# Two graph-attention layers: transposing p1 and x1 on VectorE and through DRAM instead of on TensorE

### Which function is being tuned?

```python
def gat_layer(x, mask, W, a_src, a_dst, bias, concat):      # layer 0, twice
    xl = (x @ W).reshape(B, N, H, F)
    asrc = jnp.einsum('bnhf,hf->bnh', xl, a_src)
    adst = jnp.einsum('bnhf,hf->bnh', xl, a_dst)
    e = leaky_relu(asrc[:, :, None, :] + adst[:, None, :, :], 0.2)
    e = jnp.where(mask[..., None], e, -1e9)
    attn = softmax(e, axis=1)
    return jnp.einsum('bsdh,bshf->bdhf', attn, xl) (+ bias, heads joined)
h = elu(gat_layer(x, mask, W1, ...)); h = gat_layer(h, mask, W2, ...)
x = layernorm(x + h)                                         # this is x1
Wh = x @ W                                                   # layer 1
e = where(adj > 0, leaky(s_i[:, :, None] + s_j[:, None, :]), -9e15)
h_prime = einsum('bij,bjf->bif', softmax(e, axis=1), Wh)
out = layernorm(x + leaky(h_prime))
```

### What does the change do?

p1 and x1 no longer pass through TensorE. VectorE transposes each in 32 x 32 blocks, every block staying where it is (into z1's buffer and into `x1_blocks`), SP stores the 128 x 512 result in DRAM in one transfer, and four transfers read it back with the blocks in transposed places, each a run of 32 elements (128 bytes). The splits then read SBUF instead of PSUM, and the low parts of p1 and x1 are made on GpSimd instead of VectorE. Layer 0's second projection and all that follows it run one step later (134 steps instead of 133, one more ring buffer), and the order of the steps on all five engines is new. The score columns of the four heads leave in one transfer instead of four. The diff, cut to its core:

```diff
-    RING = 5
-    STEPS = B + 5
+    RING = 6
+    STEPS = B + 6
...
+        p1_n, p1_t = sb("p1_n", [P, H, N]), sb("p1_t", [P, H, N])
...
+        x1_blocks, x1_t = sb("x1_blocks", [P, D]), sb("x1_t", [P, D])
...
+        p1_d = nc.dram_tensor("p1_d", (2, N, H * N), F32, kind="Internal").ap()
+        x1_d = nc.dram_tensor("x1_d", (2, N, D), F32, kind="Internal").ap()
...
-                    for h in range(H):
-                        sp.dma_start(att1_d[c, h].rearrange("(b j) -> b j", b=4),
-                                     att1t[24 + h::32, :]).then_inc(col1_out[c], 16)
+                    sp.dma_start(att1_d[c].rearrange("b h j -> (b h) j"), att1t[0::8, :]).then_inc(col1_out[c], 16)
...
+            def blocks_out(g, r, made_s, in_s, blocks, dram, out_s):
+                c = r % 2
+                if live(g):
+                    wait(sp, made_s, g)
+                    wait_dma(sp, in_s, g - 2, c, 4)
+                    sp.dma_start(dram[c], blocks).then_inc(out_s[c], 16)
+
+            def blocks_back(g, r, out_s, hi_s, lo_s, dram, turned, in_s):
+                c = r % 2
+                if live(g):
+                    wait_dma(sp, out_s, g, c)
+                    wait(sp, hi_s, g - 1)
+                    wait(sp, lo_s, g - 1)
+                    for q in range(4):
+                        sp.dma_start(turned[32 * q:32 * q + 32, :].rearrange("i (k b j) -> i k b j", k=4, b=4),
+                                     dram[c].rearrange("(b i) (k q j) -> q i k b j", b=4, k=4, q=4)[q]
+                                     ).then_inc(in_s[c], 16)
+
+            def p1_blocks_out(g, r):
+                blocks_out(g, r, p1b_s, p1t_in, z1[:, :, :].rearrange("p h n -> p (h n)"), p1_d, p1_out)
+
+            def p1_blocks_back(g, r):
+                blocks_back(g, r, p1_out, p1_hi_s, p1_lo_s, p1_d, p1_t[:, :, :].rearrange("p h n -> p (h n)"), p1t_in)
+
+            def x1_blocks_out(g, r):
+                blocks_out(g, r, x1b_s, x1t_in, x1_blocks[:, :], x1_d, x1_out)
+
+            def x1_blocks_back(g, r):
+                blocks_back(g, r, x1_out, x1_hi_s, x1_lo_s, x1_d, x1_t[:, :], x1t_in)
...
-                columns2(i - 2, r - 2)
-                back2(i - 2, r - 2)
+                columns2(i - 3, r - 3)
+                back2(i - 3, r - 3)
+                x1_blocks_back(i - 4, r - 4)
+                p1_blocks_out(i - 1, r - 1)
+                columns1(i, r)
+                p1_blocks_back(i - 1, r - 1)
+                back1(i, r)
                 load_adj(i + 2, r + 2)
                 load_xt(i + 2, r + 2)
-                store_res(i - 5, r - 5)
-                columns1(i, r)
-                back1(i, r)
-                load_x(i, r)
+                load_x(i - 1, r - 1)
+                store_res(i - 6, r - 6)
                 if is_step(i, 0):
                     for u in PARTS3:
                         load_part(u)
-                columns3(i - 3, r - 3)
-                back3(i - 3, r - 3)
+                columns3(i - 4, r - 4)
+                back3(i - 4, r - 4)
+                x1_blocks_out(i - 3, r - 3)
...
-            def pt1(g):
-
-                if live(g):
-                    wait(pe, p1_n_s, g)
-                    wait(pe, x1_lo_s, g - 2)
-                    for k in range(H):
-                        mm = pe.transpose(score[:, k * N:(k + 1) * N], p1_n[:, k, :], ident[:, :])
-                    mm.then_inc(pt1_s, 1)
...
+                    wait(pe, ht_hi_s, g - 1, 2)
+                    wait(pe, ht_lo_s, g - 1, 2)
                     wait(pe, p1_hi_s, g)
                     wait(pe, xl_hi_s, g)
                     wait(pe, xl_lo_s, g)
-                    for half in range(2):
-                        for k in (2 * half, 2 * half + 1):
-                            for n, v in enumerate((xl_hi, xl_lo)):
-                                pe.matmul(heads[:, half, (k % 2) * F:(k % 2 + 1) * F], p1_hi[:, k, :],
-                                          v[:, k * F:(k + 1) * F], start=(k % 2 == 0 and n == 0), stop=False,
-                                          skip_group_check=True)
-                        if half == 0:
-                            wait(pe, p1_lo_s, g)
-                        for k in (2 * half, 2 * half + 1):
-                            mm = pe.matmul(heads[:, half, (k % 2) * F:(k % 2 + 1) * F], p1_lo[:, k, :],
-                                           xl_hi[:, k * F:(k + 1) * F], start=False, stop=(k % 2 == 1),
-                                           skip_group_check=True)
-                        mm.then_inc(av1_s, 1)
+                    for k in range(H):
+                        for n, v in enumerate((xl_hi, xl_lo)):
+                            pe.matmul(heads[:, k // 2, (k % 2) * F:(k % 2 + 1) * F], p1_hi[:, k, :],
+                                      v[:, k * F:(k + 1) * F], start=(k % 2 == 0 and n == 0), stop=False,
+                                      skip_group_check=True)
+                    wait(pe, p1_lo_s, g)
+                    for k in range(H):
+                        mm = pe.matmul(heads[:, k // 2, (k % 2) * F:(k % 2 + 1) * F], p1_lo[:, k, :],
+                                       xl_hi[:, k * F:(k + 1) * F], start=False, stop=(k % 2 == 1),
+                                       skip_group_check=True)
+                        if k % 2 == 1:
+                            mm.then_inc(av1_s, 1)
...
-            def x1t(g, r):
-
-                c = r % 2
-                if live(g):
-                    wait(pe, x1_s, g)
-                    for k in range(KT3):
-                        mm = pe.transpose(score[:, k * P:(k + 1) * P], x1[:, c, k * P:(k + 1) * P],
-                                          ident[:, :])
-                    mm.then_inc(x1t_s, 1)
...
-                xw1(i, r, [0])
-                x1t(i - 3, r - 3)
-                xw1(i, r, [1, 2])
-                pt1(i - 1)
-                xw1(i, r, [3])
-                av3(i - 4)
+                xw1(i, r, [0, 1])
+                ht(i - 2, 0)
+                xw1(i, r, [2, 3])
+                ht(i - 2, 1)
+                hw2(i - 2, [0, 1])
+                av3(i - 5)
+                xw3_high(i - 4, [0, 1])
+                pt2(i - 3)
+                xw3_high(i - 4, [2, 3])
+                xw3_low(i - 4)
+                av2(i - 3)
                 av1(i - 1)
-                xw3(i - 3, [0, 1, 2])
-                ht(i - 1, 0)
-                xw3(i - 3, [3])
-                pt2(i - 2)
-                ht(i - 1, 1)
-                hw2(i - 1, [0, 1])
-                av2(i - 2)
-                hw2(i - 1, [2, 3, 4, 5, 6, 7])
+                hw2(i - 2, [2, 3, 4, 5, 6, 7])
...
-            def p1_halves(g):
-                if live(g):
-                    wait(act, pt1_s, g)
+            def p1_halves(g, r):
+                if live(g):
+                    wait_dma(act, p1t_in, g, r, 4)
                     wait(act, av1_s, g - 1, 2)
-                    act.activation(p1_hi[:, :, :].rearrange("p a b -> p (a b)"), score[:, :],
-                                   ACT.Copy).then_inc(p1_hi_s, 1)
+                    act.activation(p1_hi[:, :, :], p1_t[:, :, :], ACT.Copy).then_inc(p1_hi_s, 1)
...
-                x2_halves(i - 2)
                 if is_step(i, 1):
                     attention_hi(PARTS2)
-                x1_halves(i - 3)
+                elu_exp(i - 2, 1)
+                leaky3(i - 5)
+                x2_halves(i - 3)
+                ht_halves(i - 2, 0)
+                exp3(i - 5)
+                x1_halves(i - 4, r - 4)
                 if is_step(i, 3):
                     attention_hi(PARTS3)
+                p3_halves(i - 5)
                 xt_halves(i + 1, r + 1)
-                leaky3(i - 4)
-                normalise3(i - 5, r - 5)
-                exp3(i - 4)
-                p3_halves(i - 4)
-                p1_halves(i - 1)
-                leaky2(i - 2)
-                exp2(i - 2)
-                leaky_out3(i - 4)
+                normalise3(i - 6, r - 6)
+                ht_halves(i - 2, 1)
+                leaky2(i - 3)
+                exp2(i - 3)
+                leaky_out3(i - 5)
+                p1_halves(i - 1, r - 1)
+                p2_halves(i - 3)
+                wh_halves(i - 4)
                 elu_exp(i - 1, 0)
-                elu_exp(i - 1, 1)
                 xl_halves(i)
-                root_guess(i - 4, ln3, mv3_s, lnv3_s, guess3_s)
-                ht_halves(i - 1, 0)
-                p2_halves(i - 2)
-                ht_halves(i - 1, 1)
-                wh_halves(i - 3)
+                root_guess(i - 3, ln2, mv2_s, lnv2_s, guess2_s)
+                root_guess(i - 5, ln3, mv3_s, lnv3_s, guess3_s)
                 if is_step(i, 0):
                     weight_hi(PARTS2[3:])
                 if is_step(i, 1):
                     weight_hi(PARTS3)
                 leaky1(i)
-                root_guess(i - 2, ln2, mv2_s, lnv2_s, guess2_s)
-                exp1(i, [0, 1])
```

(176 more changed lines are left out.)

24 lines of the change are left out of this document (9 added, 15 removed).

### What does the profiler show before the change?

The page is one execution under the profiler, slowest core; times in us unless marked ns, Lnnn a source line. Parts: engine busy times, 40 slices in busy tenths (PEclk is TensorE's granted clock), DMA queues, the critical chain, the costliest instruction groups (busy, mean ns, idle before and its releaser), DMA issues.

```text
span 2592.8 us, 58516 instructions
## 1 busy us (share of the span) xinstructions
PE 2494.8 (96%) x18304; PEld 2422.7 (93%) x18304; DVE 1786.8 (69%) x4737; ACT 1853.1 (71%) x4750; POOL 1328.7 (51%) x1289
## 2 busy tenths in 40 slices
PE   5999999999999999999999999999999999999995
PEld 4999999999999999999999999999999999999994
DVE  7666667677676666666676666767767666666663
ACT  3677777777777777777777777777777777777773
POOL 3455555555555555555555555555555555555541
PEclk8999999999999999999999999999999999999997
DMA  4221222222222222222222222222222212212210
GB/s 162 56 67 60 69 62 66 62 67 68 60 68 68 60 69 68 60 69 67 60 70 66 61 69 63 64 66 64 67 61 67 68 60 68 68 60 70 67 50 26
DMA packets 138691, 171.71 MB, mean 66 GB/s; under 512 B 20752, under 2 KB 69904, under 8 KB 138384
## 3 DMA queue, kind: packets, MB, share of 16 engines
q1 hardware_dynamic: 138384, 167.97, 21.1%
HBM read 133.96 MB, written 33.95 MB: 65 GB/s over the span
## 4 chain that ended last, share of the span: by engine, by line
PE 42%; issue 29%; POOL 19%; ACT 5%; DVE 4%; DMA 1%; POOLq 0%; SPq 0%; DVEq 0%; ACTq 0%
PE wide L339 18%; PE pair L339 14%; POOL xl_lo L1015 6%; POOL p_n L954 3%; POOL x_b L967 2%; PE heads L405 2%; POOL y L1000 2%; PE pair L448 2%; POOL mask L988 2%; DVE ht_lo L795 2%; PE score L448 2%; ACT ht_hi L587 1%; ACT lr L653 1%; POOL z L961 1%; POOL mask L992 1%
## 5 line engine op out<-in xcount | busy, mean ns | idle before, releaser
L339 PE MATMUL pair<-w_hi,ht_hi 128*128 128x258 f32 x2048 | 422.6, 288 | 31.1 <-DVE ht_lo L795 31.1
L339 PE MATMUL pair<-w_lo,ht_hi 128*128 128x258 f32 x2048 | 414.9, 284 | 0.0
L339 PE MATMUL pair<-w_hi,ht_lo 128*128 128x258 f32 x2048 | 414.4, 283 | 0.0
L339 PEld LDWEIGHTS pair<-w_hi,ht_hi 128*128 128x128 f32 x2048 | 325.3, 190 | 69.3 <-issue 57.9
L1015 POOL TENSOR_TENSOR xl_lo<-xl,xl_hi 128x1024 fp32r<-128x1024 f32 x128 | 305.3, 2385 | 162.7 <-ACT xl_hi L548 162.7
L339 PE MATMUL wide<-w_hi,xt_hi 128*128 128x344 f32 x1536 | 349.8, 335 | 20.3 <-DVE w_lo L724 11.2
L339 PE MATMUL wide<-w_lo,xt_hi 128*128 128x344 f32 x1536 | 329.6, 323 | 0.0
L339 PE MATMUL wide<-w_hi,xt_lo 128*128 128x344 f32 x1536 | 327.0, 321 | 0.0
L339 PEld LDWEIGHTS pair<-w_hi,ht_lo 128*128 128x128 f32 x2048 | 319.9, 191 | 0.0
L339 PEld LDWEIGHTS pair<-w_lo,ht_hi 128*128 128x128 f32 x2048 | 317.8, 190 | 0.0
L795 DVE SCALAR_TENSOR_TENSOR ht_lo<-heads,ht_hi 128x512 fp32r<-128x512 f32 x256 | 177.1, 692 | 173.3 <-ACT ht_hi L587 173.1
(11 more groups left out here) (113 smaller groups left out, 6384.2 us busy)
## 6 DMA issues: line engine op xcount, KB each, us to landing
xt<-in_x_t SPq DMA_DIRECT2D x128, 256.0 KB, 3.2
rows<-att_d SPq DMA_DIRECT2D x128, 256.0 KB, 3.4
x_in<-in_x SPq DMA_DIRECT2D x128, 256.0 KB, 3.6
out<-res SPq DMA_DIRECT2D x128, 256.0 KB, 2.7
rows<-att_d SPq DMA_DIRECT2D x256, 64.0 KB, 3.1
adj<-in_adj_t SPq DMA_DIRECT2D x128, 64.0 KB, 3.1
att_d<-att1t SPq DMA_DIRECT2D x512, 0.5 KB
w_raw<-in_w SPq DMA_DIRECT2D x9, 512.0 KB, 4.0
```

The lines of the kernel that those rows point to most:

```text
L339: mm = pe.matmul(d, lhs[a], rhs[b](ch), start=(k == 0 and n == 0), stop=(k == kts - 1 and n == 2), skip_group_check=True)
```

### What were the times without the change?

| what | value |
| --- | --- |
| time, median of 3 | 2593.71 us (2593.12 to 2594.06) |
| the profiled execution | 2594.58 us, span 2592.8 us |
| granted TensorE clock, mean | 0.987 |
| busy, share of the span: PE, DVE, ACT, POOL | 96%, 69%, 71%, 51% |
| one step (transpose of the score columns, 21 times from 1008.6 to 1399.9 us) | 19.57 us |
| chain of waits, by engine | PE 42%, issue 29%, POOL 19%, ACT 5%, DVE 4%, DMA 1% |
| POOL: scores z of the four heads (L1007) | 1.17 us |
| POOL: residual sum (L1000), residual and bias (L967) | 1.29 us each |
| ACT: Prelu of one head (L556), accumulator read after its exp (L566) | 0.39 us, 0.19 us |
| ACT: x1 from y2 (L666), split of p1 (L573) | 0.82 us, 0.60 us |
| DVE: 32 columns turned in 32 x 32 blocks (L752) | 0.21 us |
| one DMA issue on SP (L253) | 0.48 us |

### What did the forecast say?

The prediction took a chain through DRAM closing within one step as the bound: 18.8 us plus further issues and small runs, put at about 22.3 us; 128 x 22.3 + 90 gives about 2940 us, range 2490 to 3350.

### Faster or slower?

Slower: a run takes 27.0% more time than it did.

| what | before | after |
| --- | --- | --- |
| time, median | 2593.41 us | 3293.39 us (3291.51 to 3297.39) |
| ratio, 95% interval | | 1.2699 (1.268 to 1.2718) |
| span of the profiled execution | 2592.8 us | 3292.6 us |
| one step | 19.57 us | 25.05 us |
| granted TensorE clock, mean | 0.987 | 0.898 |

The kernel became 27% slower. The step after is read from the 16 starts of one line from 1000.0 to 1375.7 us; 128 steps of 25.05 us make 3206 us, and the other 87 us of the time are filling and draining. No engine is at its limit any more; the busiest, TensorE, works for 81% of the span.

What follows compares the result with a forecast made beforehand.

Steps and rivals of the forecast that it cites:

- TensorE's gain: On TensorE, two groups of four transposes go at 0.44 us each, saving 0.88 us a step, leaving about 18.7 us.
- A chain through DRAM closes within a step: From p1's split through GpSimd, ScalarE, store and loads to the next split; it makes the step about 22.3 us.
- 18.8: Chain of engine work, store, small load and next split, 18.1 us, plus an estimated 0.7 us of semaphore hops.
- 1.4 for three further issues: The four loads add their other three issues, at least 1.4 us a step.
- the 3.5: Us taken for the four loads' 2048 runs of 128 bytes, instead of 8 us at the queue's mean per packet.
- the 0.7 us that I had estimated: The turn in 32 x 32 blocks within the chain, estimated at 0.7 us a step.
- GpSimd's bias sum and scores, 2.46 us: GpSimd's chain terms after the residual sum: a bias sum of 1.29 us and the scores, 1.17 us.
- a mean of 63 ns a packet: The queue's mean from 21.1% of 16 engines over 138384 packets; 128 runs per DMA engine would take 8 us.
- 3.1: Us for a small load to land, a chain term following the store's 2.7 us.
- can lengthen it: The loads of x1, ahead in the same queue, can lengthen the step or time; no size given.

### Why the direction was right and the size wrong

**The main cause.** Each step now holds two trips through DRAM, p1's and x1's, one behind the other in a ring through SP, ScalarE, GpSimd and VectorE, so the step went from 19.57 to 25.05 us while TensorE rested. With both trips left out, and all else of the change kept, the kernel took 2426 us (before 2593, after 3293): the trips cost 867 us, 6.8 us in each of 128 steps, which is more than the whole loss of 700 us.

**TensorE's gain: right, and it came.** I worked out 0.88 us a step for the eight transposes that go, and about 18.7 us as the step that TensorE alone would allow. Without the trips the step was 18.3 us and TensorE had no gap: 1.3 us less than before, of which 0.25 us were gaps of TensorE in the kernel before (5.1 of 400 us). The gain was there, and off the path that sets the end.

**A chain through DRAM closes within a step: right.** I added up ScalarE's, GpSimd's and VectorE's work from p1's split to the next p1's split, a store and four loads, and got 22.3 us. (The terms as written, 18.8, 1.4 for three further issues and 3.5, make 23.7 us; 22.3 holds only if the 3.5 contains the issues, and so I read it here.) With x1's trip left out, so that p1's trip stood alone, the step was 21.3 us and the time 2808 us, 1 us below the chain, and the turn in blocks took the 0.7 us that I had estimated. That the sum came so near is in part luck. Its trip was 2.2 us too dear, as the next paragraph shows, and one stretch was too cheap: between the residual sum and the heads' Prelus I counted GpSimd's bias sum and scores, 2.46 us, and it took 4.0 us, because the Prelus stood on ScalarE behind a wait for layer 1's score columns.

**The price of the trip: somewhat too high.** I gave 3.5 us, on top of a landing, to three further issues and 2048 runs of 128 bytes, from a mean of 63 ns a packet. The profile after shows 4.4 us from the first issue to the split where I had 3.1 + 3.5 = 6.6; the four issues take 2.6 us and the last load lands 2.4 to 2.5 us after its own issue. With one load in runs of 2 KB for each trip the step fell by only 1.35 us a trip, on average. The queue's busy share rose from 21% to 36%, so it never became a limit. The Trainium skill, "DMA: Bandwidth & Descriptors", section "Anatomy of one DMA — SWDGE (gpsimd) path", gives a DMA about 2 us of fixed cost whatever its size, most of it completion; it speaks of transfers issued from GpSimd. The 2.0 to 2.5 us that the trips' stores and loads, issued from SP, took to land agree with it in size; how much of them is completion no run here shows.

**The step that failed: x1's trip was left out of the sum.** I wrote that the loads of x1, ahead in the same queue, "can lengthen it", and gave that no price. It was not the queue that joined them, but the order on the engines. SP issues x1's loads only after a round of score columns; ScalarE splits p3, the attention weights of layer 1, behind x1; VectorE's low part of p3 waits for that split, and the heads' score columns wait behind it; SP issues p1's loads behind the store of those columns. So p1's trip began when x1's was over, and x1's trip put 3.8 us into each step: 21.3 us became 25.05, 2808 us became 3293. Moving two lines, so that p3 is split ahead of x1 and p1's store leaves ahead of x1's loads, took 269 us back with all transfers kept (3024 us).

**What it was not.** In the profile after, in the step that was followed, TensorE runs over 5 us at half its clock, behind a rest of 3.07 us. With small matmuls put into that rest the granted clock rose from 0.898 to 0.962 and the kernel took 3328 us, no less: the lost clock fell into time that TensorE would have waited anyway. The Trainium skill, "TensorE: Matmul & The Clock Gate", Part 1, says that the array's clock is gated to half when it has been idle and comes back with work; the trace agrees in kind (0.50 behind the rest, 0.97 later in the step), but the runs show that a true effect need not be the cost.

**Open.** VectorE's low part of p3, on the ring, took 1.17 us after and 0.71 before. With p3 split ahead of x1 it ran while GpSimd was idle and took 0.35 us; after, it ran beside GpSimd's low part of x1. So some 0.8 us of the step after is this, and a part of what the reordering and the left-out trip of x1 gave back may be it and not the wait for the loads. No run changed it alone.

### What carries over to other kernels?

A round trip through DRAM that closes within a pipeline step can cost most of its delay, however little of the queue it uses (36% here): price it from the first issue to the first use (4.4 us here, beside 0.44 us of TensorE for the same transposition; the two trips cost 3.8 and 2.6 us a step when left out singly), and price every trip. Then ask whether two trips overlap, by following each engine's own order, since an instruction that waits for one trip holds up all that stands behind it, also what starts the other. A trip that must be made might be given a step of its own between store and use, so that its delay falls beside work and not between; no run here tried that.

### What did the runs show of the hardware?

- Small runs were cheaper than expected: a load of 64 KB in 512 runs of 128 bytes landed 2.4 to 2.5 us after its issue, where loads of 64 KB of the score rows took 3.1 us before and 2.8 us after. Their issue on SP took 0.63 us each, against 0.37 to 0.52 us for one plain load of 256 KB.
- A rest of 3.07 us was followed by over 5 us at a granted clock of 0.50; three matmuls of 512 columns took 1.48 us from the first start to the next group (1008.73 to 1010.21) there, and 0.70 us (1003.92 to 1004.62) with the rest filled.
- VectorE's low part of p3 (128x128) took 0.35 us while GpSimd was idle. Where it started during a GpSimd operation it ended some 0.15 us behind that one's end, in four kernels: after (it took 1.17 us, to 1008.63; GpSimd's low part of x1 to 1008.48), before (0.72 us, to 1007.52; GpSimd's bias sum to 1007.36), without x1's trip (0.42 us, to 1000.93; GpSimd to 1000.78) and without trips (0.49 us, to 1007.69; GpSimd to 1007.55). Why it waits is not shown.
